# Attention block with ternary feed-forward: batches written out, weight quantisation on GpSimd, new instruction orders

## The diff under test

Every engine's loop over three batches is replaced by the body written out three times, with constants where registers stood. The rounding moves from VectorE (two operations for each weight matrix) to GpSimd (three, with a new buffer q_low); all three matrices have 128x1536 elements. GpSimd's wait for the rotation table ahead of its first roots is taken out; VectorE still waits for the table before its first projected block. All strings of order are new; those of the start are shown.

```diff
-            with eng.Fori(0, NB - 1) as b:
+            for b in range(NB - 1):
                 body(b, b + 1)
             body(NB - 1, None)

 TENSOR_START
-    "EEPEPEPEPEPEPEPPoKmmmmmmmWmmmmmmmmmmmmmmmmmmmmmWWmmmmmmmWmWWq"
+    "EEPEPEPEPEPEPEPPoKmmmmmWmmmmmmmmmmmmmmmmWmmmmmWWmmmmWWmmmmmmq"
 SCALAR_START
-    "EEEPEEEEPEPPPPKWWWWWWq"
+    "EEEEEEPPEEPPPPKWWWWWWq"
 VECTOR_START
-    "PPRRPPRRPPRRoPPRRzzzmmmmmmmmmmmmmmmmmmmmmmmmmmmmmmmmmmmmi"
+    "PPRRPPRRPPRRoPPRRmmmmmmmmmmmmmmmmmmmmmmmmmmmmmmmmmmmmi"
 GPSIMD_START
-    "P"
+    "Pzzz"

 VectorE
-            def quantise(b, i):
-                dve.wait_ge(raw_in, 16 * 5)
-                dve.wait_ge(w_abs, 3)
-                dve.wait_ge(w_thr, 2)
-                nc.vector.tensor_scalar(q16[:, i, :], raw[:, i, :], thr[:, i, 1:2], None,
-                                        ALU.is_lt).then_inc(w_low, 1)
-                dve.wait_ge(w_low, i + 1)
-                nc.vector.scalar_tensor_tensor(out=q16[:, i, :], in0=raw[:, i, :], scalar=thr[:, i, 0:1],
-                                               in1=q16[:, i, :], op0=ALU.is_gt,
-                                               op1=ALU.subtract).then_inc(w_q, 1)
 GpSimd
+            def quantise(b, i):
+                pool.wait_ge(raw_in, 16 * 5)
+                pool.wait_ge(w_abs, 3)
+                pool.wait_ge(w_thr, 2)
+                if i > 0:
+                    pool.wait_ge(w_q, i)
+                past_waits(pool)
+                nc.gpsimd.tensor_scalar(q16[:, i, :], raw[:, i, :], thr[:, i, 0:1], None,
+                                        ALU.is_gt).then_inc(w_low, 1)
+                nc.gpsimd.tensor_scalar(q_low[:], raw[:, i, :], thr[:, i, 1:2], None, ALU.is_lt).then_inc(w_low, 1)
+                pool.wait_ge(w_low, 2 * (i + 1))
+                nc.gpsimd.tensor_tensor(q16[:, i, :], q16[:, i, :], q_low[:], ALU.subtract).then_inc(w_q, 1)
...
-            pool.wait_ge(rope_in, 16)
             for h in range(2):
                 mean_x(0, h)
-            run_start({"project": rotate}, GPSIMD_START)
+            run_start({"project": rotate, "quantise": quantise}, GPSIMD_START)
```

More of the change, by code:

```diff
@@ L86 @@
     "stats_x": BLOCKS, "mean_x": numbered(NC), "norm_x": BLOCKS, "turn_x": BLOCKS, "project": BLOCKS, "rotated": BLOCKS,
-    "times_wo": BLOCKS, "y_spread": BLOCKS, "y_square": BLOCKS, "y_mean": BLOCKS, "residual": BLOCKS, "add_x": BLOCKS,
+    "keep_v": BLOCKS, "keep_y": BLOCKS, "times_wo": BLOCKS, "y_spread": BLOCKS, "y_square": BLOCKS, "y_mean": BLOCKS, "residual": BLOCKS, "add_x": BLOCKS,
     "x1_spread": BLOCKS, "x1_mean": BLOCKS, "scaled": BLOCKS, "split_x": BLOCKS, "turn_x1": BLOCKS, "lower": BLOCKS,
@@ L91 @@
 START_STEPS = STEPS | {"max": by_group(NA, 1), "split": [(0,)], "turn_queries_max": [(0,)], "total": [()],
-                       "quantise": numbered(3), "turn_weights": numbered(3 * KT), "centre": numbered(KT + 1)}
+                       "quantise": numbered(3), "turn_weights": numbered(3 * KT), "centre": numbered(KT), "bias_out": [()]}
 SCALAR_STEPS = {"values": [(g, qd) for g in range(NG) for qd in ENDS]}
@@ L108 @@
 TENSOR_START = ordered((
-    "EEPEPEPEPEPEPEPPoKmmmmmmmWmmmmmmmmmmmmmmmmmmmmmWWmmmmmmmWmWWq"), START_STEPS)
+    "EEPEPEPEPEPEPEPPoKmmmmmWmmmmmmmmmmmmmmmmWmmmmmWWmmmmWWmmmmmmq"), START_STEPS)
 TENSOR_WHOLE = ordered((
-    "ssmssmmssmmssmsmvmmsmsssQmsmvsmssmmsssmmvvsmmmvsmsmstmmsssmvsmsmmsssmmvmsmsmssvmsmssmmsssvssmmssqssv"
-    "mmsmsssmmvvsmssmmmsvsssmtmsmmssvsssmmmssvvmsmssQmsmssmvvsmmsstmmssmmssvmsmssmsmvsmsmssmsmsmssvsssqvv"
-    "msssmmssmvmmsssmtmmsssvsssmmsvsssmmssvvmmsbmsssvbsmmsssmmtmsmssmvmsmsmssmmsmssmvsmssmmsvsssEvssEPssq"
@@ L114 @@
-    "vvvEPEPEssPEssPssEPEtsssPsssPsssvsssvssvvKtsssbvwsMsMwssMswssMMsswMssvvsssMMsTvsssvsssMMssTssvTvvMTt"
-    "MMGbMOMwMMwMGwOwGOGOGMTOGTOTMTMMGOGOGMdMMdMOGMMOGMMOMGOMdMMdMMddNdd"), STEPS)
-TENSOR_LAST = ordered((
[L117 to L121, removed]
+    "ssmssmsmQmmsssmmvmssmmssmsvsssmmsmssmsmvvssmmmsvmmsssmmsmvmmsssmtmsmmsssmmvsmssmmsmssvvsssmmmssqmvss"
@@ new lines @@
+    "smmssmmssvvmssmmmsssmvsmssmmssmtsssmmssvvvmssmmQssmvmmtmsssmmsmsvsmmssmvmsssmmmssmsmsvsssvssqsmsmmss"
+    "svvssmsmmssvmmsssmvmsmsstsmmsssvssmmmssvvssmmsbsmssmmvmmsmssbmmssmsmvsmtmmsssvmssmmssvsEvsssEPsssqEs"
+    "PssvvvEsssPtEPssvsssEPEsssPEsssPssvvvssstPsssbvwKwssswssvssMsMswssMMTsssvsMMsssvssMMssvsssvTMvvtTMMb"
+    "TMwMGwOMwGOGOwMGOGOTGOMTTMMTdMMGOMMdGOGMMOMGMdMOMMGOMGMOMMdMMdMdNdd"), STEPS)
+TENSOR_LAST = ordered((
+    "ssmsmsssmQssmmvmmmsssvmsssmmmsssvsmmsvmmssmmvmssmmssmmsvmmsssmtmmmsssmmsvmmsmssvssmsmmsmssvsmsqssvss"
+    "mmmsssmmvvmssmtsmmssvssmmmsssvssmmssmssvvsmmQsmsmmvsmmsstmssmmsmssvsmssmvssmmmssvsmmsssvssmmsvssqsmm"
+    "smssmssmmvvmsssvsssmmsmssssmmsssmmssvvvmmsssmtmmsssmmvsssmmmvsssmmbssmmmvmssmbmmsssmtssvsssvssqssvss"
+    "sssvvsssvsssssstssvsvvssstbssswsswssswssvsswsssvssvssssvTsssvsTsssvTvvTtGbOwGwOGwOGwOGOGOTTTTddGOGOG"
+    "OGOddGOGOdddd"), STEPS)
@@ L123 @@
 SCALAR_START = ordered((
-    "EEEPEEEEPEPPPPKWWWWWWq"), START_STEPS, SCALAR_STEPS)
+    "EEEEEEPPEEPPPPKWWWWWWq"), START_STEPS, SCALAR_STEPS)
 SCALAR_WHOLE = ordered((
-    "ssssssssssssssssssssvQssssssssssssssssssssssssssqssssssvsssssssssssssssvssssssQsssssssssssssssssssss"
-    "qssssssvsssssssssssssssvsbssssbsssssssssssssssssssEsssssEvEqEEssssEEssEssssssssssssssvKbssssssssssss"
-    "ssssssTssssssssTssTvTgbpgpggTppggTTTpgpgppggppggppN"), STEPS, SCALAR_STEPS)
+    "ssssssssQssssssssssssvsssssssssssssssssssssssssqsssssssssvssssssssssssvsssQssssssssssssssssssssssssq"
@@ L129 @@
+    "ssssssssvsssssssssssssssssvsssbssssbsssssssssssEsssEssqssssEEvsssssEsEssEssssssssEvsssbsssKsssssssss"
+    "ssssssTssssssssssTvTbTgpggpgppTggpTpTTgpggpgppggppN"), STEPS, SCALAR_STEPS)
 SCALAR_LAST = ordered((
-    "ssssssssQsssssssssssvsssssssssssssssssssssssssssqsssssssvssssssssssssssssvssssQsssssssssssssssssssss"
-    "ssqvsssssssssssssssssssssvssssssssssssssbsssssbsssssssqssssssvssssssssssssvssssbsssssssssssssTssTsss"
-    "TsssssssssTvggbppggpgpTpgTTTpgpggpgppggpp"), STEPS, SCALAR_STEPS)
+    "ssssssssQssssssssssvsssssssssssssssssssssssssssqssssssvssssssssssssssssvsssQssssssssssssssssssssssss"
@@ L134 @@
+    "qssssssvssssssssssssssssvssssssssssssbssssbssssssssssqsssssssvssssssssssssvsssbsssssssssssssssssssss"
+    "TssssTsssTvTbggppggpgpgpTTpTTggppggppggpp"), STEPS, SCALAR_STEPS)
 VECTOR_START = ordered((
-    "PPRRPPRRPPRRoPPRRzzzmmmmmmmmmmmmmmmmmmmmmmmmmmmmmmmmmmmmi"), START_STEPS)
+    "PPRRPPRRPPRRoPPRRmmmmmmmmmmmmmmmmmmmmmmmmmmmmmmmmmmmmi"), START_STEPS)
 VECTOR_WHOLE = ordered((
-    "mmmmmmmmmmmmmmmmmmAmmmmmmtmmmmmmmmmAmmmnimmmmmmmmmmmmAmmmmAtmmmnBmmmAAmmmmmmmmAmmmtmmmniAmmmmmmmmmtB"
-    "mmmmmnCmmmCmmCCmmmmmmmmmmmmmmmmmtiCnCCCPRPPRRPPRRPPRPRRtntnwyMZMwryaMZwMxyMZrXMarwacyxZxXMrMXaclxXcl"
@@ L139 @@
-    "MclMMltnMMMgMwMyZMwryaZwxyrZgXawrxyacZggxrXXalxcMXclMclMlggMMggMMMdMdDgDMMgfMfMgMgMdDMMdfDMMfdDIdfDf"
+    "mmmmmmmmmmmmmmmmAmmmmmmmmmmmmmmmmmmmmtinmmmmmmmmAmmmmmmmmmmmtAAnmmmmmmmmtmmAmmmmmmmBinmmAmmmCCmmmAmm"
+    "mmmmmtAnmmmmmmmmmmmmmmmmmmCmmmiBtnCCCCCPPRRPPRRPPtRnPtRnPRRwyZrawyZxwXyrZacMMrwxyaMMXZMMrxlaXcxMMXMl"
+    "cctnlMMlMwMywZygZMrrawgyxagZXwxyMZXcgrraaxxlXXgcgclcMlMMlMMgMdDMdDfgMMgfMMMgdMMDgMMgMMdfDMMfdMDIdfDf"
     "dDdDff"), STEPS)
 VECTOR_LAST = ordered((
-    "mmmmmmmmmmmmmmmmmmmmmmmmmmmmmmmmtmnmmmimmmmmmmmmmmmmmmtnmmmmmmmmmtnmmmmmmmmmmmmimmmmmmmtmmmmmmmmmmmm"
@@ L143 @@
-    "nmmmmmmmmmmmmmmmmmitntntnwyZwyrZawyxZrXaracxxXwXlycZclraxXlclgtngwyZgwryagZwxyrZwayxrXXZagcxrXaclxXc"
-    "lclglgdDdDffgggdDggdDffdDdDffdDdDff"), STEPS)
+    "mmmmmmmmmmmmmmmmmmmmmmmmmmmmmmmmtmnmmmimmmmmmmmmmmmtnmmmmmmmmmmmmmmmtnmmmmmmmmmimmmmmmmmmmmmmmmmmmmm"
+    "mmmtmmnmmmmmmmmmmmtintntnwyZwyrZawyxrZawyrZxXaXrcaxxXXclccllltnwyZgwrygaZwxygZrXwayrZgaxrXcgxcalxXgX"
+    "lcclldDdgDggffgddDDggffdDdDffdDdDff"), STEPS)
 GPSIMD_START = ordered((
-    "P"), START_STEPS, GPSIMD_STEPS)
+    "Pzzz"), START_STEPS, GPSIMD_STEPS)
@@ L148 @@
 GPSIMD_WHOLE = ordered((
-    "sssssssskssssBssssssssBssssPssssZZZXsZXsXsXspZZZXpZXXXppppppDDpfpfpDpDffDDffDDff"), STEPS, GPSIMD_STEPS)
+    "sssssssskssssssBsssssssBsPssssssZZXZZXsssXsXZZppXZZXppXXppDDpppffpDppDffDDffDDff"), STEPS, GPSIMD_STEPS)
 GPSIMD_LAST = ordered((
-    "sssssksssssssssssssssssssssssZZZXXXZsXssspZpZZpXZXXXppppDDffpppDppDffDDffDDff"), STEPS, GPSIMD_STEPS)
+    "sksssssssssssssssssssssssssssZZZZXXssXXssZpZpZpZXXppXXpDDppppfDDfppffDDffDDff"), STEPS, GPSIMD_STEPS)
 X_STEPS = ("turn_queries", "turn_queries_max", "turn_out", "turn_back", "times_wo")
@@ L203, in build @@
         w3T = sb("w3T", [P, HT, D], F16)
+        q_low = sb("q_low", [P, HT * D], F16)
         zero = sb("zero", [P, 1])
@@ L983, in _ @@
                 norm_x(0, t)
-            run_start({"project": first_project, "rotated": rotated, "total": total, "quantise": quantise,
+            run_start({"project": first_project, "rotated": rotated, "total": total,
                        "max": lambda b, g, u: max_unit(b, g, u, A_BANKS), "split": split_max}, VECTOR_START)
```

## The computation

```python
def _quantize(w):
    gamma = jnp.mean(jnp.abs(w))
    return jnp.clip(jnp.round(w / (gamma + EPS)), -1.0, 1.0)
def _L0_ffn_ref(x, w1, w2, w3):          # w1, w2: 704 x 256; w3: 256 x 704
    x1 = _bitlinear(x, w1)
    x2 = _bitlinear(x, w2)
    return _bitlinear(jax.nn.sigmoid(x1) * x2, w3)
# attention: 16 query heads and 4 key heads of 16, rotary table, causal softmax
q = (x @ Wq + bq); k = (x @ Wk + bk); v = (x @ Wv + bv)
xq, xk = _apply_rope(q, cos, sin), _apply_rope(k, cos, sin)
qk = jnp.where(causal, einsum('bhtd,bhsd->bhts', xq, xk), -inf)
o = einsum('bhts,bhsd->bhtd', softmax(qk) * 256 ** -0.5, xv)
x = x + _layernorm(attention(_layernorm(x)) @ Wo + bo)
x = x + _layernorm(_L0_ffn_ref(_layernorm(x), w1, w2, w3))
```

## The kernel as it stood

| what | value |
|---|---|
| time, median of 3 runs | 797.14 us (797.08 to 799.52) |
| profiled execution, its own time | 800.27 us |
| its span | 797.6 us |
| busy: TensorE / VectorE / ScalarE / GpSimd | 91% / 81% / 60% / 31% |
| VectorE has mean and variance of all 8 first blocks at | 8.49 us (8.11 + 0.38) |
| maximum of one 128x512 tile on VectorE (L838) | 683 ns, 576 times |
| GpSimd, subtraction of 128x512 (L1056) | 1160 ns each |
| GpSimd, selection on 128x512 (L1039) | 642 ns each |
| turning the tokens of one group on TensorE (L427, 8 transposes at 65.54) | 0.64 us |
| granted TensorE clock, 0 to 20 / 20 to 40 / 40 to 60 / 60 to 80 / 80 to 100 us | 1.00 / 0.89 / 0.77 / 0.83 / 1.00 |
| granted TensorE clock, 250 to 270 us (first turn of the loop) | 0.91 |
| instructions executed | 16772 |
| moved by the two instruction queues | 1.15 MB |

### One profiled run, no edit

One profiled execution on the slowest core, in us unless ns is written; L12 is line 12 of the kernel. 1 busy time (PEld: TensorE's weight loads), 2 busy tenths in 40 slices (PEclk: granted clock), 3 DMA queues, 4 the chain that ended last, 5 costly groups with the idle time before them and its releaser, 6 DMA issues.

```text
span 797.6 us, 16772 instructions
## 1 busy us (share of the span) xinstructions
PE 724.3 (91%) x4678; PEld 338.9 (42%) x4678; DVE 647.3 (81%) x1389; ACT 480.5 (60%) x1030; POOL 250.5 (31%) x441
## 2 busy tenths in 40 slices
PE   2688999999997999999988999999989999999975
PEld 1423344454544344454445344455445433334433
DVE  4997999877986998986988899886998897855654
ACT  3615787777342778857442678867542678777431
POOL 3001023113465031121457222211456321213466
PEclk9878999999999999999999999999999999999989
DMA  6040000001002200001001300001000200000001
GB/s 217 21 138 1 1 2 2 1 1 41 16 7 65 93 1 1 2 2 40 15 1 41 122 2 2 1 2 37 18 2 27 80 1 1 1 2 1 1 15 39
DMA packets 19711, 21.22 MB, mean 27 GB/s; under 512 B 2720, under 2 KB 17312, under 8 KB 19616
## 3 DMA queue, kind: packets, MB, share of 16 engines
q1 hardware_dynamic: 19616, 20.06, 8.3%
HBM read 11.67 MB, written 4.19 MB: 20 GB/s over the span
## 4 chain that ended last, share of the span: by engine, by line
PE 78%; DVE 10%; issue 5%; ACT 2%; POOL 2%; DMA 1%; SPq 0%; DVEq 0%; POOLq 0%; ACTq 0%
PE psF L529 17%; PE psF L506 16%; PE psA L485 15%; PE psF L584 8%; PE psA L421 5%; PE psX L555 4%; DVE pmax L838 3%; PE psA L488 3%; PE psX L539 2%; PE psX L605 2%; PE psA L605 2%; PE psX L427 1%; POOL rt L1008 1%; PE psA L410 1%; PE psX L548 1%
## 5 line engine op out<-in xcount | busy, mean ns | idle before, releaser
L838 DVE TENSOR_REDUCE pmax<-psA 128x4 f32<-128x512 f32 x576 | 365.6, 683 | 43.7 <-PE psA L485 33.1
L692 ACT ACTIVATE probs<-psF 128x512 f32<-128x512 f32 (+3 forms) x768 | 328.5, 493 | 118.7 <-PE psF L506 115.6
L485 PE MATMUL psA<-kpad,qta 128*128 128x512 bf16 x576 | 200.0, 389 | 8.7 <-DVE pmax L838 4.6
L506 PE MATMUL psF<-qtb,kpad 128*128 128x512 bf16 (+3 forms) x768 | 196.9, 331 | 9.2 <-issue 6.3
L1039 POOL TENSOR_SCALAR_AFFINE_SELECT probs<-probs 128x512 f32<-128x512 f32 x128 | 82.1, 642 | 379.0 <-ACT probs L692 378.9
L506 PEld LDWEIGHTS psF<-qtb,kpad 128*128 128x128 bf16 x768 | 69.4, 98 | 134.7 <-ACT probs L692 75.4
L529 PE MATMUL psF<-probs,vones 128*32 128x512 f32 (+3 forms) x1152 | 117.0, 496 | 0.0
L485 PEld LDWEIGHTS psA<-kpad,qta 128*128 128x128 bf16 x576 | 55.2, 99 | 92.8 <-DVE pmax L838 54.3
L1056 POOL TENSOR_TENSOR probs<-gt,probs 128x512 f16<-128x512 f32 x48 | 55.2, 1160 | 42.4 <-ACT probs L729 42.4
L1008 POOL TENSOR_TENSOR rt<-ve,neghalf 128x1 f32<-128x1 f32 (+1 forms) x104 | 62.0, 596 | 8.6
L719 ACT ACTIVATE sg<-psF 128x512 f32<-128x512 f32 x48 | 28.1, 593 | 50.7 <-PE psF L584 50.7
(11 more groups left out here) (96 smaller groups left out, 753.2 us busy)
## 6 DMA issues: line engine op xcount, KB each, us to landing
x_pre<-in_L_attn_x SPq DMA_DIRECT2D x8, 512.0 KB, 4.0
kpad<-ktall SPq DMA_DIRECT2D x64, 64.0 KB, 2.0
x_res<-in_L_attn_x SPq DMA_DIRECT2D x4, 1024.0 KB, 8.0
out<-outb SPq DMA_DIRECT2D x32, 128.0 KB, 1.7
probs<-in_L_ffn_w SPq DMA_DIRECT2D x2, 640.0 KB, 7.4
probs<-in_L_ffn_w SPq DMA_DIRECT2D x1, 704.0 KB, 9.3
wqkv<-in_L_attn_Wq SPq DMA_DIRECT2D x1, 256.0 KB, 4.7
wo<-in_L_attn_Wo SPq DMA_DIRECT2D x1, 256.0 KB, 8.4
```

Source lines behind the costliest of these rows:

```text
L485: mm = nc.tensor.matmul(psA[:, bank, :], qta[:, g % 2, qi * P:(qi + 1) * P], kpad[:, g, :, j * P:(j + 1) * P], start=True, stop=(j < qi))
L506: nc.tensor.matmul(psF[:, U % S_BANKS, 0:CH - skip], kpad[:, g, h, j * P:(j + 1) * P], qtb[:, g % 2, c * CH + skip:(c + 1) * CH], start=Tr ...
L692: nc.scalar.activation(probs[:, Q % RING, h, 0:n], psF[:, U % S_BANKS, 0:n], ACT.Exp).then_inc(exp_done, 1)
L838: nc.vector.tensor_reduce(pmax[:, qi, :, j], psA[:, max_bank(g, u, banks)[0], :].rearrange("p (h k) -> p h k", h=GH), AX.X, ALU.max).then_ ...
```

## Timing with the edit

Change in run time: +0.84%.

The changed kernel takes 803.76 us (median of 6 runs, 803.31 to 804.61) against 797.02 us before; the ratio is 1.0084, 95% interval 1.0068 to 1.0100. The profiled execution of after took 803.51 us, with a span of 801.8 us.

The account below looks back on a forecast made before the run. TensorE was taken as busy nearly without a break inside a batch, leaving gains in the start and loop turns: 4.4 + 2.5 + 6.3 + 3.6 = 16.8 us off 797.1 gives 780.3 us; range 773 to 787.

Parts of the forecast that it names:

- The loops: At two turns of the batch loop: TensorE's pauses of 3.2 us each go in straight code, 6.3 us together.
- The clock behind the turn: Score matmuls behind each loop turn: clock below full goes in straight code, 1.8 us a turn, 3.6 us in all.
- my two terms: At the loop turns: 6.3 us for TensorE's pauses and 3.6 us for the low clock behind them.
- The rotation table: In the start: without GpSimd's wait for the table, normalising begins at about 8.5 us, 4.4 us earlier.
- The rounding: In the start: VectorE freed of rounding, first maximum at about 38.3 us instead of 40.85, worth 2.5 us.
- the only danger seen: Start: slow GpSimd comparisons delay first scores by some 35 us, time about 815 us; chance of a slower kernel 0.04.
- The new orders: Inside the batches: little idle time to win, so they could give or take 3 us or so.

## Review

### Why the prediction was wrong

The forecast was 780 us; the kernel takes 803.8 us, slower than the 797.0 before. The main cause is in the new orders of the batches, which lengthen the stretch behind a batch's last exponential: with only these put back, the changed kernel took 795.95 us, 7.8 us less. The second is the rounding on GpSimd, which holds up VectorE: with only that put back on VectorE it took 797.55 us, 6.2 us less. With both put back it took 789.25 us. Writing the loops out alone took 6.6 us off the kernel before, and the early roots with the new orders of the start another 1.2. Against the forecast, the loops gave 3.3 us less than hoped, the early roots 3.2 less, the rounding cost 6.2 instead of giving 2.5, and the orders, put at nothing with 3 either way, cost 8.3 (797.55 less 789.25): 23.5 us in all, which is the distance from 780.3 to 803.8.

**The loops: right.** The step said that TensorE's pauses of 3.1 and 3.2 us, where each engine's loop over the batches jumps back, go and that straight code pays nothing for it. With the loops alone written out the kernel took 790.49 us against 797.11, and the last product of a batch is followed by the first score at once. The Trainium skill names a stall of instruction fetch at a taken branch whose target is not at hand: "Branching breaks sequential prefetch" (Runtime: NRT & Kernel Launch, Instruction fetch mechanics). The traces agree with it in place, 3.1 and 3.2 us at the two taken branches and none at a batch's end in straight code; none of them shows the fetch itself.

**The clock behind the turn: too large.** I took another 1.8 us for each of two turns from a stretch behind the first in which the granted clock was 0.50 (254.4 to 257.0 us). Behind the second, two score matmuls took 0.60 us and not 1.03 and the granted clock was 1.00, so that turn had none; and the loops written out gave 6.6 us where my two terms made 9.9. The 0.33 us that I set beside the 1.03 was no fair measure either: it is a piece of two products of 384 columns, not 512. One profiled execution, which took 800.27 us where the median was 797.1, was read as if all were like it.

**The rotation table: right up to TensorE, then mostly lost.** The step said 4.4 us, from GpSimd no longer waiting for that table. Normalising began at 8.87 us instead of 12.95; yet with the rounding and the batch orders put back the gain over the kernel with only its loops written out was 1.2 us. Between those two kernels TensorE's first transpose came 3.8 us earlier, the end of the projections 1.9 us and the first score 1.2 us. About half of the first loss is ScalarE's new order, which sums two weight matrices ahead of the last copies and lets TensorE stand for 1.0 us. The other half is a projection that ran at half its later pace (2.55 as against 1.29 us), as it did not in the changed kernel; why is not known. The step took a gain at the head of a chain for a gain at its end.

**The rounding: the sign was wrong.** The step had VectorE relieved of 8.3 us of rounding the weights and gave 2.5 of them to the end; the only danger seen was that GpSimd might be slow. It was not slow enough for that: each matrix took 4.2 + 4.2 + 3.1 us, 35 us in all, done at 60.9 us, and TensorE never waited for it. What happened is that VectorE could not run beside it. Two products with the rotation table took 3.8 and 3.6 us instead of 0.8, the addition behind them 3.4 instead of 0.5, each ending within 0.4 us of the GpSimd operation beside it, and the last rotated block came at 37.7 us. With GpSimd held back until that block was there, the same operations took 0.8 and 0.5 us. An addition between them, with one input from PSUM, kept its 0.40 us, and the 36 maxima, which read PSUM, took 681 ns each, most of them beside GpSimd's rounding, and 681 ns with the rounding on VectorE. The Trainium skill has the rule (SBUF — State Buffer, Who interferes with whom): a VectorE instruction with two SBUF inputs contends with a GpSimd instruction that reads SBUF. The ports that the two engines share are, it says, "an exclusive lock", and "Issue order, not op shape, decides who blocks"; a VectorE instruction with at most one SBUF input does not contend, "outside the 2-port perf modes". By that rule, the traces agree on all sides: what stood still had two SBUF inputs and began 0.04 to 0.3 us behind a GpSimd operation, and what kept its time had one or none. The prediction asked only when GpSimd would be done, not what VectorE had to do beside it: three long GpSimd operations were set free while VectorE still had its last products and sums to do, on the critical chain.

Nor was there 2.5 us to win. With GpSimd held back and nothing to round on VectorE, the first maximum came 7.2 us behind the last rotated block, where the kernel before needed 8.3, so 1.0 us was to be had at that point. The prediction had 5.8 us for turning, copying and spreading the keys. In the changed kernel they took 6.1 (1.1 to turn, 1.0 to copy, and 4.0 until TensorE could begin: 2.0 to send the keys off and 2.0 on the way), and the first tile to be reduced took TensorE another 1.0.

**The new orders: mis-sized.** The prediction gave them 3 us either way, since inside a batch there is little idle time to win. There was little to win, but there was something to lose. The new orders bring the last exponential of a batch 2.5 us nearer, mostly by putting work off, and then have too little for TensorE to do where VectorE is behind: it stands, the granted clock over the stretch is 0.97 (0.94 in the changed kernel), and the time from the last exponential to the next batch's first is 57.1 us where the old order takes 52.7. About 2.0 of these 4.4 us are the work put off and 2.4 are the order itself: with the rounding on VectorE and the old order only behind the last score, the stretch took 54.7 us, and the kernel's span was 787.9 instead of 794.8 us, although on the chip of that run the kernel before took 2.4 us longer.

What stays open: the new orders were compared as whole strings of four engines, or joined at one point. Which single step in the tail would be enough to move wasn't tried, nor were the new orders of the start put back, nor the rounding cut into shorter GpSimd operations.

### What to carry to other kernels

Before work is moved to an engine that is idle, list what the engine next to it does at that moment and from which memory: here 35 us of GpSimd work that TensorE never waited for cost 6 us, because three short VectorE operations on the critical chain stood still beside it. An order of instructions is a change of its own, to be measured alone: where one engine is behind, keep a large independent product for TensorE at that place, for what it loses is the pause and, where the clock falls, time in the next products too. And a gain at the head of a chain counts only as far as the engines behind it let it through.

### What the runs showed of the hardware

A taken branch at the end of a loop's body cost TensorE 3.1 and 3.2 us; the same code in a straight line had no pause there, only six waits of 0.2 to 0.3 us elsewhere, and the instruction queues moved less (0.89 MB as against 1.15). And TensorE's twelve matmuls of the projection back took 1.47 us at a granted clock of 1.00 and 2.77 us at 0.50, behind three pauses of 0.8 to 1.3 us.
